# Expert token rows gathered through a slot table made on TensorE, in place of 16 scatters to memory

## The edit

A second set of small matrix products makes the inverse table: for every choice, a one-hot row over the 128 places (`slot_hot`, VectorE) and a one-hot row over the 16 experts times the token's number (`row_of`, GpSimd; three pieces, so that each is exact in bfloat16) are multiplied on TensorE and summed over all chunks. The sum tells, for each expert and place, which token lies there. The normalized tokens go to memory in order (`xtok`, four plain DMAs), and GpSimd fetches each expert's 128 rows with one indirect DMA by that table. The output rows of all experts are known at once (`outrow`). Besides that, the square root is taken as exp(0.5 ln q), two table loads of ScalarE are placed by hand, the transposed tokens of the last batch are copied by ScalarE, the weights of the two choices are worked out later (`shares`), all four shared units 0 to 3 stand before the experts, and the order of the units is written out for each engine. The zero fill of `xbuf` goes away with it.

The diff, cut to its core; `turn_tokens`, `weights`, `gate_up_unit`, `turn_hidden`, `out_unit` and `step` of TensorE are moved up in the file, `step` with the same condition `n == NS` as on VectorE:

```diff
-        plan = [("stats",), ("gate", 0), ("choose", 0), ("norm",), ("turn3",), ("place", 0), ("xT3",), ("logits",), ("gate", 1),
-                ("hidden", 0), ("log",), ("turn", 0), ("gate", 2), ("soft",), ("choose", 1), ("place", 1), ("out", 0), ("hidden", 1),
-                ("turn", 1), ("hidden", 2), ("out", 1), ("gate", 3), ("turn", 2), ("hidden", 3)]
...
-            sp.wait_ge(s["pv_mm"], STEPS)
-            sp.wait_ge(s["scattered"], 16 * 2 * NC)
-            def load_tokens(e, slot):
-                if not (isinstance(e, int) and e < SL):
-                    sp.wait_ge(s["a_tr"], e - SL + 1)
-                sp.dma_start(etok[:, slot, :], xbuf[ds(CAP * e, CAP), :]).then_inc(s[f"tok_ld{slot}"], 16)
+            for b in range(B):
+                sp.wait_ge(s["ln3_norm"], CB * (b + 1))
+                sp.dma_start(xtok[S * b:S * b + S, :].rearrange("(c p) d -> p c d", p=P),
+                             xn[:, CB * b:CB * b + CB, :]).then_inc(s["tok_stored"], 16)
...
             for part, (c0, c1) in enumerate(PARTS):
-                if part == 1:
-                    pool.wait_ge(s["ln3_norm"], NC)
-                pool.wait_ge(s["addr_ready"], part + 1)
-                for c in range(c0, c1):
-                    for k in range(2):
-                        pool.indirect_dma_start(xbuf, bass.IndirectOffsetOnAxis(addru[:, k, c:c + 1], 0), xn[:, c, :],
-                                                None, bounds_check=NE * CAP - 1, oob_is_err=False
-                                                ).then_inc(s["scattered"], 16)
-
+                pool.wait_ge(s["assigned_ready"], part + 1)
+                for k in range(2):
+                    pool.tensor_tensor(row_of[:, k, c0:c1, :, :],
+                                       hot[:, k, c0:c1, :].rearrange("p c (o e) -> p c o e", o=1).to_broadcast([P, c1 - c0, 3, NE]),
+                                       tval[:, k, c0:c1, :].rearrange("p c (j o) -> p c j o", o=1).to_broadcast([P, c1 - c0, 3, NE]),
+                                       ALU.mult).then_inc(s["row_of_made"], 1)
+
+            def gather_tokens(e):
+
+                if e >= SL:
+                    pool.wait_ge(s["a_tr"], e - SL + 1)
+                pool.indirect_dma_start(etok[:, e % SL, :], None, xtok, bass.IndirectOffsetOnAxis(gidx[:, e:e + 1], 0),
+                                        bounds_check=T - 1, oob_is_err=False).then_inc(s[f"tok_ld{e % SL}"], 16)
+
+            pool.wait_ge(s["pv_mm"], STEPS)
+            pool.wait_ge(s["tok_stored"], 16 * B)
+            pool.wait_ge(s["gidx_ready"], 1)
+            for e in range(SL):
+                gather_tokens(e)
+            pool.wait_ge(s["outrow_made"], 1)
+            pool.wait_ge(s["dram_zero"], 16)
             for e in range(NE):
-                pool.wait_ge(s["outrow_made"], e + 1)
+                if e + SL < NE:
+                    gather_tokens(e + SL)
                 pool.wait_ge(s["out_used"], NS + e + 1)
                 pool.indirect_dma_start(ypair, bass.IndirectOffsetOnAxis(outrow[:, e:e + 1], 0), yb[:, e % SL, :], None,
                                         bounds_check=2 * T - 1, oob_is_err=False).then_inc(s[f"y_st{e % SL}"], 16)
...
-                nc.scalar.activation(lgt["root"][:, c0:c1, :], lgt["q"][:, c0:c1, :], ACT.Sqrt).then_inc(s["root_ready"], 1)
+                nc.scalar.activation(lgt["nabs"][:, c0:c1, :], lgt["q"][:, c0:c1, :], ACT.Ln,
+                                     bias=tiny[:]).then_inc(s["lnq_ready"], 1)
+                act.wait_ge(s["lnq_ready"], part + 1)
+                nc.scalar.activation(lgt["root"][:, c0:c1, :], lgt["nabs"][:, c0:c1, :], ACT.Exp,
+                                     scale=0.5).then_inc(s["root_ready"], 1)
...
-            for what, *unit in plan:
-                if what == "gate":
-                    if unit[0] == 1:
-                        part_exp(1)
-                        part_log(1)
-                        part_root(1)
-                    gate_unit(unit[0], unit[0] % 2)
+            gate_unit(0, 0)
+            gate_unit(1, 1)
+            nc.scalar.preload_act_table_set("natural_log_exp_and_others")
+            act.wait_ge(s["xT3_tr"], B)
+            nc.scalar.copy(xnT[:, :, S * (B - 1):S * B],
+                           bank[XT3_BANK[B - 1]][:].rearrange("p (k t) -> p k t", k=KC)).then_inc(s["xT3_copied"], 1)
+            part_exp(1)
+            part_log(1)
+            part_root(1)
+            gate_unit(2, 0)
+            gate_unit(3, 1)
             for e in range(2):
                 tokens_unit(e, e)
-            for n in range(NS - 1, PEEL):
+            gate_unit(NS, 0)
+            for n in range(NS, PEEL):
...
-                after(n)
+                    V.tensor_tensor(hotx[:, k, c, :], hot[:, k, c, :], pos, ALU.mult).then_inc(s["pos_used"], 1)
+                dve.wait_ge(s["pos_used"], 2 * part + 2)
                 after(rt(V.tensor_reduce(pk[:, :, c], hotx[:, :, c, :], AX.X, ALU.add)))
-                rt(V.tensor_scalar(clampk[:, :, c], pk[:, :, c], float(CAP - 1), None, ALU.min))
-                after(rt(V.tensor_scalar(invk[:, :, c], pk[:, :, c], float(CAP), None, ALU.is_ge)))
-                V.tensor_copy(addru[:, :, c], addrk[:, :, c]).then_inc(s["addr_ready"], 1)
+                for k in range(2):
+                    V.tensor_tensor(slot_hot[:, k, c, :], slots[:].rearrange("p (o q) -> p o q", o=1).to_broadcast([P, c1 - c0, CAP]),
+                                    pk[:, k, c].rearrange("p (c o) -> p c o", o=1).to_broadcast([P, c1 - c0, CAP]),
+                                    ALU.is_equal).then_inc(s["slot_hot_made"], 1)
+
+            def rows_of_slots():
+
+                dve.wait_ge(s["inv_mm"], 1)
+                V.tensor_reduce(gsum[:], bank[INV_BANK][:, 0:2 * NE].rearrange("p (j e) -> p e j", j=2), AX.X,
+                                ALU.add).then_inc(s["gsum_made"], 1)
+                dve.wait_ge(s["gsum_made"], 1)
+                V.tensor_scalar(gidx[:], gsum[:], -1.0, 0.0, ALU.add, ALU.max).then_inc(s["gidx_ready"], 1)
+                V.tensor_scalar(vacant[:], gsum[:], 0.0, NONE, ALU.is_equal, ALU.mult).then_inc(s["vacant_made"], 1)
+                dve.wait_ge(s["vacant_made"], 1)
+                V.scalar_tensor_tensor(vacant[:], bank[INV_BANK][:, 2 * NE:3 * NE], -1.0, vacant[:], ALU.add,
+                                       ALU.add).then_inc(s["vacant_made"], 1)
+                dve.wait_ge(s["vacant_made"], 2)
+                V.tensor_tensor(outrow[:], vacant[:], gsum[:], ALU.add).then_inc(s["outrow_made"], 1)
...
-            softplus(0)
+                if n == STEPS + 3:
+                    softplus(0)
+                    score(0)
...
-            def output_rows(e, slot):
-
-                V.tensor_scalar(vacant[:], row, 0.0, NONE, ALU.is_equal, ALU.mult).then_inc(s["vacant_made"], 1)
-                dve.wait_ge(s["vacant_made"], e + 1)
-                V.scalar_tensor_tensor(outrow[:, ds(e, 1)], row, -1.0, vacant[:], ALU.add,
-                                       ALU.add).then_inc(s["outrow_made"], 1)
...
+            ln_stats(B - 1, "ln3", "x3_ready")
+            choose(0)
+            ln_norm(B - 1, "ln3")
+            place(0)
+            negative_magnitude(1)
+            hidden_unit(0, 0)
+            log_argument(1)
+            hidden_unit(1, 1)
+            softplus(1)
+            turned_unit(0, 0)
+            score(1)
+            choose(1)
+            turned_unit(1, 1)
+            place(1)
+            out_unit(0, 0, None)
+            rows_of_slots()
+            out_unit(1, 1, None)
+            for n in (2, 3):
+                hidden_unit(n, n % 2)
+            for n in (2, 3):
+                turned_unit(n, n % 2)
+            shares(0)
+            shares(1)
+            for n in (2, 3):
+                out_unit(n, n % 2, None)
+            hidden_unit(NS, 0)
+            for n in range(NS, PEEL):
                 step(n, n % 2, (n - NS + 3) % SL)
...
+            def slot_rows(part):
+
+                c0, c1 = PARTS[part]
+                pe.wait_ge(s["slot_hot_made"], 2 * part + 2)
+                pe.wait_ge(s["row_of_made"], 2 * part + 2)
+                for k in range(2):
+                    for c in range(c0, c1):
+                        mm = M.matmul(bank[INV_BANK][:, 0:3 * NE], slot_hot[:, k, c, :],
+                                      row_of[:, k, c, :, :].rearrange("p j e -> p (j e)"),
+                                      start=(c == 0 and k == 0), stop=(c == NC - 1 and k == 1))
+                if part == 1:
+                    mm.then_inc(s["inv_mm"], 1)
+
             def turn3(b):
-                tr(b, "xT3", "ln3_norm", XT3_BANK[b % 2], (s["xT3_copied"], b - 1) if b >= 2 else None)
+                tr(b, "xT3", "ln3_norm", XT3_BANK[b],
+                   (s["pos_used"], 2) if b == B - 1 else (s["xT3_copied"], b - 1) if b >= 2 else None)
...
+                if n == STEPS + LAG + 1:
```

(217 more changed lines are left out.)

24 lines of the change are left out of this document (8 added, 16 removed).

## The computation

```python
xt = x.reshape(-1, 256)                                  # T = 1024 rows
scores = sqrt(softplus(xt @ gate_w.T))                   # 16 experts
_, idx = top_k(scores + gate_b, 2)
w = take_along_axis(scores, idx, axis=1); w = w / sum(w, axis=1)
e = idx.reshape(-1)
onehot = one_hot(e, 16)
pos = sum(onehot * (cumsum(onehot, axis=0) - 1), axis=1) # place in the expert's queue
valid = pos < 128                                        # CAP = 128 rows of an expert
buf = zeros((16, 128, 256)).at[e, where(valid, pos, 0)].add(where(valid, x_pairs, 0))
g = einsum('ecd,eid->eci', buf, W1); u = einsum('ecd,eid->eci', buf, W3)
out = einsum('eci,edi->ecd', silu(g) * u, W2)            # inner width 176
y = sum over the two choices of out[e, pos] * w * valid
shared = (silu(xt @ Ws1.T) * (xt @ Ws3.T)) @ Ws2.T
return y + shared
```

## Baseline

| | us |
|---|---|
| median of three runs (lowest to highest) | 354.63 (353.71 to 359.68) |
| the profiled execution, its own time | 352.74 |
| its span | 350.9 |
| PE busy in the span | 302.5 (86%) |
| DVE busy | 244.4 (70%) |
| ACT busy | 166.9 (48%) |
| POOL busy | 98.2 (28%) |
| the 16 scatters to xbuf on POOL, busy | 15.9 |
| the 16 scatters to ypair on POOL, busy | 15.5 |

### One profiled run, no edit

One profiled execution on the slowest core, in us unless ns is written; L12 is line 12 of the kernel. 1 busy time (PEld: TensorE's weight loads), 2 busy tenths in 40 slices (PEclk: granted clock), 3 DMA queues, 4 the chain that ended last, 5 costly groups with the idle time before them and its releaser, 6 DMA issues.

```text
span 350.9 us, 5645 instructions
## 1 busy us (share of the span) xinstructions
PE 302.5 (86%) x1874; PEld 208.9 (60%) x1874; DVE 244.4 (70%) x614; ACT 166.9 (48%) x327; POOL 98.2 (28%) x182
## 2 busy tenths in 40 slices
PE   4899999999997879999999999696164699999980
PEld 2557888888886546666666665472142355655540
DVE  4465898879678796888988988924957234444457
ACT  2554463653241367888788787356332022222102
POOL 3437951428000131111111200300167402333313
PEclk9999999999999978999999999888556579999995
DMA  6810551440000099913014000000012312231056
GB/s 181 346 42 3 254 239 26 101 102 20 1 0 2 9 398 409 232 43 84 2 33 90 2 0 2 2 1 0 3 67 98 102 48 85 82 100 40 28 162 225
DMA packets 18920, 32.13 MB, mean 92 GB/s; under 512 B 3885, under 2 KB 14968, under 8 KB 18254
## 3 DMA queue, kind: packets, MB, share of 16 engines
q1 hardware_dynamic: 17278, 27.85, 25.0%
q0 software_dynamic: 1536, 3.68, 2.9%
q10 hardware_dynamic: 80, 0.26, 0.2%
HBM read 18.54 MB, written 9.70 MB: 80 GB/s over the span
## 4 chain that ended last, share of the span: by engine, by line
PE 74%; DVE 15%; issue 4%; ACT 3%; DMA 2%; POOL 1%; SPq 0%; POOLq 0%; DVEq 0%
PE psum L1213 14%; PE psum L1327 8%; PE psum L1434 8%; PE psum L1312 8%; PE psum L1229 7%; PE psum L1298 5%; PE psum L1451 4%; DVE mx L822 3%; PE psum L1272 3%; PE psum L1450 3%; PE psum L1144 2%; PE psum L1416 2%; PE psum L1155 2%; PE psum L1167 1%; PE psum L1369 1%
## 5 line engine op out<-in xcount | busy, mean ns | idle before, releaser
L822 DVE TENSOR_REDUCE mx<-psum 128x4 f32<-128x1024 f32 x64 | 77.6, 1222 | 14.4 <-PE psum L1298 13.8
L567 ACT ACTIVATE ex<-psum 128x512 f32<-128x512 f32 x128 | 73.1, 601 | 26.6 <-PE psum L1312 25.3
L1312 PE MATMUL psum<-qT,kband 64*128 64x256 f32 x256 | 54.1, 330 | 1.7 <-ACT ex L567 1.3
L1298 PE MATMUL psum<-kband,qT 64*128 64x512 f32 x128 | 43.7, 461 | 3.6 <-DVE mx L822 2.8
L1312 PEld LDWEIGHTS psum<-qT,kband 64*128 64x128 f32 x256 | 35.8, 195 | 18.0 <-issue 10.4
L1327 PE MATMUL psum<-ex,vpack 128*32 128x256 f32 x512 | 36.5, 406 | 1.2 <-ACT ex L567 1.2
L1229 PE MATMUL psum<-wd,hs 128*128 128x256 f32 x128 | 29.9, 383 | 1.8 <-DVE x L793 1.8
L1213 PE MATMUL psum<-xnT,wg 128*128 128x256 f32 x128 | 30.6, 382 | 0.0
L1213 PE MATMUL psum<-xnT,wu 128*128 128x256 f32 x128 | 30.2, 379 | 0.0
L1023 DVE TENSOR_TENSOR hx<-sgx,psum 128x176 f32<-128x176 f32 x24 | 8.1, 336 | 29.5 <-ACT sgx L623 26.0
L432 POOL DMA_INDIRECT ypair<-yb,outrow x16 | 15.5, 972 | 43.3 <-DVE yb L1043 43.3
(11 more groups left out here) (171 smaller groups left out, 543.5 us busy)
## 6 DMA issues: line engine op xcount, KB each, us to landing
wx<-in_wx SPq DMA_DIRECT2D x1, 8160.0 KB, 26.7
kband<-kT SPq DMA_DIRECT2D x64, 64.0 KB, 2.0
xbuf<-zeros SPq DMA_DIRECT2D x1, 2176.0 KB, 6.6
etok<-xbuf SPq DMA_DIRECT2D x16, 136.0 KB, 2.1
ypair<-zeros SPq DMA_DIRECT2D x1, 2048.0 KB, 11.2
yg<-ypair SPq DMA_DIRECT2D x8, 256.0 KB, 4.4
x<-in_x SPq DMA_DIRECT2D x4, 256.0 KB, 4.2
wg<-in_wg SPq DMA_DIRECT2D x1, 1024.0 KB, 4.8
```

The costliest lines, as they stand in the source:

```text
L567: nc.scalar.activation(ex[:, k % 2, 2 * u + v, :, :], bank[SCORE_BANKS[u]].rearrange("p (c t) -> p c t", c=CB), ACT.Exp, scale=float(HD) * ...
L822: V.tensor_reduce(mx[:, c, hd:hd + G], psum[:, b0:b0 + 2, :].rearrange("p u (v t) -> p (u v) t", v=2), AX.X, ALU.max).then_inc(s["max_done ...
L1298: mm = M.matmul(bank[MAX_BANKS[c][u]][:], qT1[rows, kv, c * P:c * P + P], kband[rows, q % 2, kv, :, :].rearrange("p v t -> p (v t)"), star ...
L1312: mm = M.matmul(bank[SCORE_BANKS[u]][:, S * c:S * c + S], kband[rows, b % 2, kv, v, c * P:c * P + P], qT2[rows, kv, :], start=True, stop=True)
```

## A guess before measuring

It took routing, the scatter queue and TensorE to bound the first stretch, TensorE's 2.83 us step the second; 354.6 less 10.6 for the first stretch plus 13 for stalls gave 357 us, range 347 to 366.

## Measured

The kernel now needs 3.8% more time.

The changed kernel takes 367.89 us, the median of four runs (367.6 to 372.01), against 357.15 us for the kernel before (four runs, 353.71 to 362.34): a ratio of 1.038, 95% interval 1.0317 to 1.0444. The profiled execution took 367.6 us, its span is 365.9 us against 350.9. Executions of one and the same kernel here lie 4 to 9 us apart, and about 4.5 us of that arise ahead of the change: the last products of attention start at 240.9 to 241.5 us in the profiles of the kernel before, of the changed kernel and of the one with four filling products, and at 245.2 to 245.9 us in the other four.

A forecast was written before the change was run, and what follows sets the result against it.

The forecast's parts named there:

- the first stretch: From routing of the last 256 tokens to the first experts' tokens: 10 to 11 us less.
- the limit that was named: First expert's tokens landing by gather at about 274 us, against 280.1 us; earlier end of routing takes some 3 us more.
- the sum: Whole kernel: 354.6 - 10.6 + 13 = 357 us.
- the scatter at 269.26 us: Before the experts: the last four of 16 scatters could start at 269.26 us, at 1.27 us each.
- The order on GpSimd as the source of a stall: Expert loop: gather of expert e+5 issues behind expert e's scatter; TensorE stalls 2.1 to 2.2 us on every second expert.
- six times: 13 us more: Expert loop: TensorE stalls of 2.1 to 2.2 us on every second expert from 5 to 15, 13 us in all.
- the landing of a scatter, 2.3 us: Gathers, first stretch and loop: each taken to land in 2.3 us, like a scatter.
- a clock that falls in the stalled loop would give over 365 us: Slower side case, expert loop: TensorE's clock falls, over 365 us; no chance of its own, slower by over 2% 0.28.

The follow-up runs named there:

- the one with four filling products: Changed kernel with four products whose results nobody reads ahead of TensorE's wait for the tokens of experts 5, 7, 9, 11, 13 and 15: 363.37 us.
- the other four: Changed kernel with gathers two places earlier (343.88 us), one place earlier (345.26 us) or seven unread products (372.83 us); kernel before with late plain loads (387.24 us).
- one place in the order: Changed kernel with the gather of expert e+5 put directly ahead of the scatter of expert e, not directly behind it: 345.26 us, ratio 0.9704 to the kernel before.

## Afterwards

### Why the prediction was wrong

The main cause of the measured outcome, stated outright: each gather was issued behind the scatter that waits for an expert's output, so the tokens of six of the eleven experts from 5 to 15 came late (5, 7, 8, 10, 12 and 14), TensorE stood idle 14.1 us, and its granted clock fell to a mean of 0.82 in the loop, the stretch from the turn of expert 4's tokens to that of expert 15's. The loop grew from 31.2 to 55.6 us. With the gathers issued two places earlier and nothing else changed, it was 31.2 us again and the kernel took 343.88 us, a ratio of 0.9643 to the kernel before.

- **What the first stretch gives: right in size, but not by the limit that was named.** The prediction put 10 to 11 us on the end of the wait for the last scatters. Measured: 7.5 us at the first tokens, which were turned at 272.63 us, and 9.6 us at the turn of expert 4, or 10.1 us counted from the last products of attention (40.1 us behind them and not 50.2). It took the first tokens' landing for the limit. Their two gathers started at 266.82 and 268.42 us and the first gathers took 3.0 to 3.1 us to land, so they were there by 271.5 us, and TensorE was busy up to 272.63 us with shared units 2 and 3, at a granted clock of 0.50 between 268 and 274 us. That the size came out is in part luck. One reading was off as well, without effect on the sum: the scatter at 269.26 us is the eleventh of sixteen, and the last four started at 271.81 to 275.64 us.
- **The order on GpSimd as the source of a stall: right in kind.** The prediction derived the chain output copy, scatter, gather, landing, and six stalls, on every second expert from 5 to 15. The trace of the changed kernel shows that chain and six stalls, but at experts 5, 7, 8, 10, 12 and 14; steps at the low clock had used up part of the wait at 7 (0.85 us), and the next one came at 8 (1.83 us). No run followed that up. The kernel before with its plain loads made about equally late lost 26.6 us in the loop, which clears the gather itself.
- **The size of the loss in the loop: this step failed.** The prediction said "six times: 13 us more"; measured are 24.3 us. Two terms were wrong. First, the stall: it took the landing of a scatter, 2.3 us, for a gather's, and the trace has a median of 2.9; with GpSimd's period per transfer at 1.33 us instead of 1.27, a stall at full clock is 2.7 us (the first one, 2.69) and not 2.1 to 2.2. At a clock held at 1.00 by filling the waits with four unread products, late tokens cost 17.6 us. Second, the clock: another 6.7 us, which the sum put at nothing and the prediction named only as "a clock that falls in the stalled loop would give over 365 us". That is what happened, and 367.89 us lies above the range of 347 to 366.
- **Whether the clock could have been in the sum.** The trace of the kernel before had TensorE busy 3.8 to 4.1 of each 6 us from 268 to 280 us, at a granted clock of 0.50, and 1.00 over the gapless 31.24 us of its loop. It also had stretches as broken as the first at a clock of 1.00, the second of them followed by 0.60 (windows of the kernel before):

```profile
108.00:114.00 6.00, 3.99 (x20) 3.41 (x20) 5.59 (x16) 0.24 (x1) 0.23 (x1) 1.00 0.01 3
...
120.00:126.00 6.00, 4.16 (x26) 2.58 (x24) 5.82 (x12) 3.05 (x5) 1.28 (x6) 1.00 0.61 207
126.00:132.00 6.00, 4.94 (x32) 3.43 (x36) 5.49 (x7) 3.63 (x8) 2.14 (x7) 0.60 1.03 416
```

So that trace had both outcomes: it did not settle that the clock would fall in a loop with a gap in every second step, but it gave no ground to put the term at nothing. The changed kernel then showed a clock of 0.62 and 0.63 over whole steps that follow waits of 2.82 and 3.15 us. The Trainium skill, "TensorE: Matmul & The Clock Gate", section "What's actually happening", says that the array's clock is gated by how busy the engine has lately been. The loops of this case agree: 1.00 without gaps, a mean of 0.82 with 14.1 us of them.
- **The Trainium skill on the landing.** "DMA: Bandwidth & Descriptors", section "Anatomy of one DMA — SWDGE (gpsimd) path", fits 2.0 us plus bytes over 436 thousand per us; for 128 rows of 1 KB that is an estimate of 2.3 us. The scatters measured 2.4, the gathers 2.9 and 2.8, so for a gather from memory the measurement decides.

What stays open: how the 9.6 us of the first stretch divide among the missing scatters, the missing table loads of ScalarE and the earlier shared units. No run took them one by one.

### What to carry to other kernels

When two kinds of transfer share one in-order queue, write down for each the event that releases it and the step that uses it: a prefetch placed behind an instruction that waits for a result inherits that result's time. Here one place in the order was worth 22.6 us (367.89 against 345.26), and with it the sign of the whole change. Where a forecast leaves TensorE with a gap in every second step, give the lower clock a term in the sum, with a chance, and not only a mention; here it was 6.7 us beside 17.6.

### What was not expected of the hardware

Six gaps of 0.85 to 3.15 us in eleven steps were enough to bring the granted clock down from 1.00 to a mean of 0.82 over 55.6 us, though the steps between them were gapless. With the waits filled by unread products, so that gaps of at most 0.74 us were left, it stayed at 1.00.

Part of the slow clock hides in the waits: TensorE was busy 10.2 us longer in the loop than in that of the kernel before, but the clock cost 6.7 us. A slower step leaves less to wait for: late tokens cost 17.6 us at full clock, and only 14.1 us of waiting were left at the lower one.

A float32 product of 128 x 352 takes two instructions of 0.3 us each on TensorE, 0.6 us together at full clock (14 instructions in 4.41 us for seven products), so a duration per instruction is not the duration of a product.
